# Attention over categorical features on eight cores: the four gathers of a step issued together, behind one more wait

## What was changed

Two of the four gathers of a step stood at the head of GpSimd's step. Now only the second half of chunk 1's gathers stays there; from chunk 2 on, all four stand together, after the number tokens and the skip product, behind the wait for the turned tokens and, in steps in which layer 0 has a chunk, behind a wait for layer 0's subtraction of this step.

```diff
                 for i in STEPS:
                     ahead3, ahead2, ahead1, this, past1, past2, past3, past4 = chunks_at(i)
-                    if ahead3:
-
-                        if ahead3 >= 2:
-                            pool.wait_ge(x_turned, ahead3 - 1)
+                    if ahead3 == 1:
                         gather(ahead3, range(NT // 2, NT))
                     if ahead2:
                         multiply_numbers(ahead2)
...
                     if ahead3 is not None and ahead3 >= 2:
 
                         pool.wait_ge(x_turned, ahead3 - 1)
-                        gather(ahead3, range(NT // 2))
+                        if this is not None:
+
+                            pool.wait_ge(sub_ready[0], this + 1)
+                        gather(ahead3, range(NT))
                     if past2 is not None:
                         multiply_worth(past2)
```

## What the kernel has to compute

```python
B, NUM_NUM, NUM_CAT, VOCAB = 2048, 13, 26, 1250
E, L, H = 64, 3, 2          # width, layers, heads
F = NUM_NUM + NUM_CAT       # 39 tokens in each row of the batch
def interact(x, wq, wk, wv, wo, wres):
    Q, K, V = [(x @ w.T).reshape(b, f, H, D) for w in (wq, wk, wv)]
    scores = einsum('bqhd,bkhd->bhqk', Q, K) / sqrt(D)
    attn = softmax(scores, axis=-1)
    out = einsum('bhqk,bkhd->bqhd', attn, V).reshape(b, f, e)
    return out @ wo.T + x @ wres.T
num_emb = num_features[:, :, None] * W_num[None] + b_num[None]
cat_emb = cat_tables[arange(NUM_CAT), cat_features]      # the gathers
x = concatenate([num_emb, cat_emb], axis=1)
for l in range(L):
    x = interact(x, W_Q[l], W_K[l], W_V[l], W_O[l], W_Res[l])
return sigmoid((x.reshape(B, -1) @ W_final.T + b_final).squeeze(-1))
```

## The kernel as it stood

| | |
|---|---|
| time, median of 3 runs | 281.61 us (279.72 to 282.99) |
| the profiled execution | 280.6 us, span of its slowest core 277.6 us |
| spans of cores 0 to 3 | 275.5, 277.4, 272.8, 277.6 us |
| spans of cores 4 to 7 | 267.6, 269.6, 268.1, 268.9 us |
| mean granted clock, cores 0 to 7 | 0.977, 0.972, 0.974, 0.972, 0.978, 0.978, 0.986, 0.968 |
| busy, share of the span (slowest core) | PE 90%, ACT 81%, DVE 80%, POOL 56% |
| chain that ended last | PE 82%, issue 5%, DVE 4%, ACT 4%, DMA 2%, POOL 2% |
| the 86 gathers (L214) | 84.8 us busy on POOL, 986 ns each |

### Profiler output for the unedited kernel

The page is one execution under the profiler, slowest core; times in us unless marked ns, Lnnn a source line. Parts: engine busy times, 40 slices in busy tenths (PEclk is TensorE's granted clock), DMA queues, the critical chain, the costliest instruction groups (busy, mean ns, idle before and its releaser), DMA issues.

```text
span 277.6 us, 7152 instructions; the slowest of 8 cores (267.6 to 277.6 us)
## 1 busy us (share of the span) xinstructions
PE 251.0 (90%) x2655; PEld 232.0 (84%) x2655; DVE 220.8 (80%) x624; ACT 223.7 (81%) x556; POOL 154.1 (56%) x187
## 2 busy tenths in 40 slices
PE   4386999999999999999999999999999999999841
PEld 4375989989899899988988989899989999998731
DVE  7442658879889898798888987998889989898761
ACT  2225598989899898898988989899889999998750
POOL 6886537366485584764846748458466544112230
PEclk9996899999999999999999999999999999999985
DMA  3000000000000000000000000000000000000000
GB/s 72 12 14 12 12 10 12 6 12 8 8 8 10 10 8 8 12 8 8 6 9 12 9 8 9 8 10 9 9 12 8 8 6 2 1 2 4 0 0 0
DMA packets 3651, 2.66 MB, mean 10 GB/s; under 512 B 2230, under 2 KB 3490, under 8 KB 3618
## 3 DMA queue, kind: packets, MB, share of 16 engines
q0 software_dynamic: 2752, 1.73, 3.1%
q1 hardware_dynamic: 617, 0.28, 0.6%
q10 hardware_dynamic: 249, 0.20, 0.3%
HBM read 2.20 MB, written 0.00 MB: 8 GB/s over the span
## 4 chain that ended last, share of the span: by engine, by line
PE 82%; issue 5%; DVE 4%; ACT 4%; DMA 2%; POOL 2%; another core or an unknown queue 1%; POOLq 0%; DVEq 0%; ACTq 0%
PE ps_s L371 20%; PE ps_y L386 14%; PE ps_val L321 11%; PE ps_t L362 7%; PE ps_y L321 6%; PE ps_key L339 6%; PE ps_key L340 5%; PE ps_key L343 5%; PE ps_worth L321 5%; DMA tok_cat<-in_tables,row_sb 1%; PE ps_x L312 1%; POOL tok_cat L214 1%; ACT probs L609 1%; ACT mix L601 1%
## 5 line engine op out<-in xcount | busy, mean ns | idle before, releaser
L214 POOL DMA_INDIRECT tok_cat<-in_tables,row_sb x86 | 84.8, 986 | 28.8 <-issue 19.1
L252 POOL TENSOR_TENSOR gain<-probs,worth 78x468 f32<-78x468 f32 (+1 forms) x22 | 30.5, 1385 | 84.2 <-ACT worth L529 84.2
L371 PE MATMUL ps_s<-keys,x_diag 128*78 128x78 f32 x774 | 67.7, 238 | 5.2 <-issue 4.5
L371 PEld LDWEIGHTS ps_s<-keys,x_diag 128*78 128x78 f32 x774 | 61.8, 153 | 10.0 <-issue 7.4
L601 ACT ACTIVATE mix<-ps_t,same 117x312 f32<-117x312 f32 (+1 forms) x132 | 60.7, 521 | 4.2 <-PE ps_t L362 4.2
L694 DVE TENSOR_REDUCE top<-ps_s 78x6 f32<-78x234 f32 x129 | 45.4, 390 | 19.4 <-PE ps_s L371 18.9
L609 ACT ACTIVATE probs<-probs 78x468 f32<-78x468 f32 (+1 forms) x66 | 38.2, 584 | 21.5 <-DVE probs L701 15.9
L676 DVE TENSOR_REDUCE den<-probs 78x12 f32<-78x468 f32 (+1 forms) x66 | 40.9, 623 | 13.0 <-ACT probs L609 12.0
L386 PE MATMUL ps_y<-mix,vals 117*64 117x117 f32 x688 | 45.0, 272 | 1.1 <-issue 0.5
L701 DVE TENSOR_TENSOR probs<-ps_s,top 78x234 f32<-78x234 f32 x129 | 45.0, 387 | 0.1
L339 PE MATMUL ps_key<-x_hi,key_hi 128*128 128x234 f32 (+1 forms) x132 | 42.3, 320 | 1.2 <-ACT x_hi L529 1.2
(11 more groups left out here) (105 smaller groups left out, 489.0 us busy)
## 6 DMA issues: line engine op xcount, KB each, us to landing
tok_cat<-in_tables,row_sb POOLq DMA_INDIRECT x86
key_in<-in_w_key ACTq DMA_DIRECT2D x1, 144.0 KB, 2.7
val_in<-in_w_val SPq DMA_DIRECT2D x1, 144.0 KB, 3.5
res_w<-in_wres_t SPq DMA_DIRECT2D x2, 32.0 KB
num_in<-in_num ACTq DMA_DIRECT2D x1, 52.4 KB
fin_in<-in_w_fin SPq DMA_DIRECT2D x1, 41.8 KB
cat_sb<-in_cat SPq DMA_DIRECT2D x1, 27.1 KB
fin_b<-in_b_fin ACTq DMA_DIRECT2D x1, 0.3 KB
```

The lines of the kernel that those rows point to most:

```text
L214: pool.indirect_dma_start(out=tok_cat[:, c, n // T, n % T, :], out_offset=None, in_=tab_rows, in_offset=bass.IndirectOffsetOnAxis(ap=row_s ...
L371: last = nc.tensor.matmul(ps_s[0:QROWS, k:k + H * F], x_diag[n][:, g, j, :, :].rearrange("p t q -> p (t q)"), keys[n][:, g, j, :, :].rearr ...
```

## A guess before measuring

TensorE was taken to bound the kernel, PE busy 11.01 of an 11.29 us step. 12 x 0.67 = 8.0 us off 277.6 gives a 269.6 span, plus 3.0 and 1.0: 273.6; predicted 273.5 us, range 270 to 282.

## Timing with the edit

| | before | after |
|---|---|---|
| time, median of 10 runs | 281.09 us (279.72 to 282.99) | 320.16 us (317.52 to 321.61) |
| the profiled execution | 280.6 us | 321.1 us |
| spans of cores 0 to 3 | 275.5, 277.4, 272.8, 277.6 us | 296.5, 318.2, 294.3, 302.9 us |
| spans of cores 4 to 7 | 267.6, 269.6, 268.1, 268.9 us | 268.0, 268.9, 267.6, 268.8 us |

A forecast was written before the change was run, and what follows sets the result against it.

The forecast's parts named there:

- the 8 us between the dies: Spans of 267.6 to 269.6 us on the second die against 272.8 to 277.6, read as few or no late-maxima stalls there.
- the new wait costs nothing: GpSimd's wait for layer 0's subtraction: GpSimd runs late, so the subtraction should be done when it gets there; no cost.
- GpSimd has slack: GpSimd's step ends in a wait for ACT, 2.47 us even where all four gathers precede it; gathers on no path.
- where the fourth gather would stand: In GpSimd's step: fourth gather starts about 6.9 instead of 7.2 us after the gain's start, running when the scores end.
- most stalls would go: First layer's maxima, held as a gather starts at the scores' end: about 12 steps lose 0.67 us each, 8.0 us saved.
- the bound on the other side: Fourth gather still holds the maxima: 0.7 us in all 16 full steps, about 284 us; slower by over 1% 0.10.

## Looking back

### Why the prediction was wrong

**The main cause.** The four indirect gathers that GpSimd issues in one row hold back TensorE's semaphore increments on the four cores of one die. In a steady step of the slowest core, ScalarE got the result of the first layer's mixing (attention weights times values) 2.56 us after TensorE's matmuls had ended, and VectorE the scores 2.19 us after; on a core of the other die the same hand-overs took 0.12 and 0.04 us. The steps there grew to 13.5 us against 10.69. Fifteen such steps make 44 us (their sum is 204.8 us against 15 x 10.69 = 160.4), and the first steps 4.8 us more, of the 49.4 us between the spans of 318.2 and 268.8 us. Of the 44 us, 2.3 go with the lower granted clock, 0.87, of two of the steps. With the gathers from chunk 2 on left out the kernel took 270.1 us, with direct loads of the same bytes from SyncE 270.0 us, with two of the four gathers at the new place 269.6 us. In the changed kernel the one step with two gathers took 10.77 us on the slowest core.

**Right: the gathers, and not the compute, make cores 0 to 3 slower in the kernel before.** The prediction put the 8 us between the dies down to steps in which the maxima start late during a gather. With the gathers from chunk 2 on left out of the changed kernel, all cores had spans of 265.2 to 267.7 us.

**Right: the new wait costs nothing.** Added alone it gave a ratio of 1.0008 (0.9973 to 1.0044), and the gathers together without it took 317.3 us.

**Right: GpSimd has slack.** Its waits for ScalarE's copy did not shrink but grew, from 2.5 to 3.2 us a step before to 5.6 us on the slowest core.

**Right, and of no use: where the fourth gather would stand.** It was to start about 6.9 us after the gain and to be running when the first layer's scores end. It started 6.94 us after it, 0.16 us before the end of the scores on core 1 and 0.40 us before it on core 7.

**Wrong: the step from there, that most stalls would go because the fourth gather would be running, and not starting, when the scores end.** The prediction took the stall for a collision of one instruction, the maxima, with the start of one gather, and priced the move by whether that start was avoided: -8.0 us. What the stall was is a late increment of TensorE, and a gather anywhere near one can delay it. The move closed the gap of about 2 us between the pairs of gathers. Before, the first layer's mixing and the second layer's transposes ended in that gap, here on core 3:

```profile
123.00 0.96 POOL L214 DMA_INDIRECT tok_cat<-in_tables,row_sb  x1 [0.27 <-issue]
...
124.09 1.02 PE L386 MATMUL ps_y<-mix,vals 117*64 117x117 f32 x16
...
125.05 0.63 PE L362 MATMUL ps_t<-ident,probs 78*117 78x78 f32 x4
...
125.57 0.37 ACT L529 ACTIVATE x_hi<-ps_y 128x234 fp32r<-128x234 f32 x1
...
126.01 0.99 POOL L214 DMA_INDIRECT tok_cat<-in_tables,row_sb  x1 [0.19 <-issue]
```

The pairs were issued until 123.96 and from 126.01, and the mixing ended at 125.11, the transposes at 125.68; their counts changed 0.03 and 0.01 us later. After, these increments too fall into the row: on core 1 their counts changed 2.5 and 3.5 us late. The prediction followed only the one consumer that was late before, and not the others that would be late at the new place. The trace of the kernel before showed more of them: in the same step the increments of two key projections changed their counts 0.45 and 0.82 us late, next to the gathers, and ScalarE lost little or nothing by it, as it was busy with other work or waiting for it.

**Wrong: the bound on the other side.** It allowed a hold of 0.7 us in each of 16 steps, 284 us. A hold is not bound by the length of one gather: over four in a row it was 1.6 us and more on all four cores, above 2 us on the slowest, and at least three different increments were held in the same step.

**A rival: a lock between VectorE and GpSimd.** The Trainium skill, "SBUF — State Buffer", section "SBUF: two separate sides", says that VectorE and GpSimd share a port pair under an exclusive lock, for VectorE's operations in a two-port mode or with two inputs in SBUF, so that one blocks while the other runs. If such a lock held the maxima, it would be a cause other than late increments. The trace doesn't bear it out: ScalarE's copy, which that lock doesn't touch, was held by 2.08 us, and VectorE's reductions started in the middle of gathers on the core that was not held (at 130.57, with a gather from 130.45 to 131.48). The Trainium skill, "DMA: Bandwidth & Descriptors", section "SWDGE vs HWDGE vs iDMA", says that GpSimd's DMAs have their descriptors written by software into rings in SBUF and that DMAs issued from SyncE never touch that path. The runs agree as far as they go: with loads from SyncE nothing was held.

**Open.** Why it is one die and TensorE's increments alone is not settled. It was cores 0 to 3 before and after the change and wherever anything was late in the experiments made on one chip, and cores 4 to 7 in the two made on another, those with four gathers at the head of the step and with two of the four, and in the kernel before beside them. So the side may go with the chip. The die with late increments is also the one whose trace has fewer records of semaphore changes (2174 to 2355 for a core after the change, against 3147 to 3157 on the other die), and most of the missing ones are of DMAs (648 to 818 against 1503 to 1513). With the direct loads some were missing too (2845 to 2862 against 2989 to 3000) and nothing was late. The runs don't tell whether both come from one congested path, or one from the other, so a part of the recording in the delay is not ruled out. The Trainium skill, "NOTIFIC — the notification-queue block", section "7.1 Overflow: three behaviours, one of which stalls the engine", says that the block that writes such records can hold back its producers inside; no run here shows whether it did. Nor was it tried whether GpSimd's descriptor work, its queue or the scattered rows are what holds the increments, since the direct loads changed all three, and with them the spacing of the four.

### What to carry to other kernels

In this kernel, indirect gathers that GpSimd issues slowed engines that have nothing to do with them, by delaying TensorE's semaphore increments. Where some cores are slower by a steady amount a step with the same busy time and clock, compare one step of a slow core with the same step of a fast one, hand-over by hand-over, before moving anything. Keep such gathers apart, in ones or twos, with gaps where TensorE's results are handed over, or issue what can be issued directly from another engine; and when one is moved, list every increment that falls due in its new place, not only the one that was late in the old.

### What the runs showed of the hardware

- On the four cores of one die, the waits for TensorE's increments ended 1.6 to 3.5 us after its matmuls during four gathers in a row (medians by core and kind of hand-over), while ScalarE's increment for VectorE took 0.03 us in the same stretch, and TensorE's took 0.04 to 0.12 us on the other die.
- The hold grows with the length of the row: 0.60 us of ScalarE's idle time with two gathers, 2.08 us with four, on the mixing's result at the same place; and 0.58 us on the slowest core of the changed kernel in its one step with two.
- The hold can outlast the issue of the last gather: by 1.1 us with the four at the head of the step, by 0.67 us with two of the four, by 1.4 us (the scores' increment) in the changed kernel.
- 78 direct loads of 78 rows of 256 bytes from SyncE, in place of 78 of the 86 gathers, left all cores at 265.9 to 267.9 us.
